# A mixture-of-experts block on one core: the split of the second weight matrix, the scaled bias and the resident residual are moved

## The chip, the cores and the metric

The kernel runs on one core of a Trainium2 chip. The metric is device time in microseconds (us) of one execution. A core has five engines that work side by side: TensorE (PE, matmuls), VectorE (DVE), ScalarE (ACT), GpSimd (POOL) and SyncE (SP, which here issues DMAs). They wait for each other only through semaphores.

## The reference

Four residual blocks follow each other on 4096 tokens of 256 features (4 sequences of 1024): a causal linear attention, a mixture of 16 experts, a Nystrom attention, and the same mixture again.

```python
x = x + attn_a(layernorm(x))       # linear attention, 16 heads
x = x + ffn(layernorm(x))          # mixture, weights w1, b1, w2, b2
x = x + attn_b(layernorm(x))       # Nystrom attention, 64 landmarks
x = x + ffn(layernorm(x))          # the same weights again
```

In a mixture the router picks 2 of 16 experts for each token, each expert takes at most 640 tokens, and computes

```python
h = gelu(packed[e] @ w1[e] + b1[e])        # 640 x 256 by 256 x 1024
expert_out = h @ w2[e] + b2[e]             # 640 x 1024 by 1024 x 256
out[token] += gate * expert_out[slot]
```

All is in float32.

## The kernel before, in words

Each of the four blocks is a stage with a barrier at its end; the two mixtures are the same function `experts` with the names `f_` and `g_`. The attention stages end by scattering each token's normalised row, with its gates, into the slots of its two experts in DRAM (`slots_dram`), and by writing the residual `x` to the DRAM target of the next mixture (L240, L1253, by SP), to which the mixture adds. The residual also has a buffer `x_tokens` of 32 tiles of 128 tokens in SBUF, which is allocated for the whole program; the Nystrom attention reads it back from the target with four DMAs (L1241), and its VectorE waits for all four (L1599).

A mixture goes over its 16 experts one after the other. To keep float32 accuracy, each operand of a product is split into a high part, rounded by ScalarE or VectorE to a reduced format (`_high`), and the rest (`_low` = value - high); three matmuls (high x high, high x low, low x high) then stand for one. One expert costs, on TensorE,

- first product: 8 chunks `c` of 128 hidden features, 12 matmuls of 320 columns each (L962 to L964). After chunks 1, 3 and 5 stand the transposes (L941) of the next expert's tokens;
- second product: 5 token tiles `t`, 8 chunks `c` each, 3 matmuls of 256 columns per chunk (L977 to L979), 120 in all. Tiles 0 and 1 do their chunks 0 to 6 first, and chunk 7 of both comes last; then tiles 2, 3 and 4 follow, two PSUM banks in turn, so that tile `t` waits until VectorE has read tile `t - 2` (L990).

Beside it ScalarE does the gelu of a chunk (L1009) and its high part `hT_high` (L1013), VectorE its low part `hT_low` (L1060, both sources in SBUF). VectorE also reads the transposed tokens out of PSUM (L1034 high, L1036 low), and makes each output tile `y` = PSUM x `weight` + `b2w` (L1072), where `b2w` is the bias `b2` times the gate of each token.

The weights of the next expert are prepared between these. `expert_w` stands in the profile for both `w1b` and `w2b`, the single buffers into which SP loads w1 and w2 (L785, L791), `f_e_w_high` and `f_e_w_low` for the split buffers of w1 and of w2. The order within an engine is that of the code in its `step`, where step `it` works on expert `it - 1` (`live(LM)`) and prepares expert `it` (`live(0)`):

- ScalarE: `w2_high` of expert `it - 1` (L1003, after the last matmul of the expert before, since `w2_high` has one buffer); gelus and high parts; `w1_high` of expert `it` (L1019).
- GpSimd: `w1_low` (L901) and `w2_low` (L903) of expert `it`; the five indirect DMAs that add the `y` tiles of expert `it - 1` to the target (L915), "the scatters" below; `b2w` of expert `it` (L923).
- VectorE: low parts of `h` and the transposed tokens; the five `y` tiles of expert `it - 1`; `placing` (L1044 to L1050: `gap`, `empty`, `row_at`, `weight`) of expert `it`.
- SP: loads of the tokens, w1 (once `w1_low` of the expert before is done), b2, and w2 (once `w2_low` of the expert before is done).

## Time and profile before

| | |
|---|---|
| time, median of 3 runs (lowest, highest) | 2407.66 us (2403.08, 2422.68) |
| profiled execution, its own time | 2412.61 us |
| its span, first to last instruction | 2410.8 us |
| mean granted TensorE clock | 0.915 |
| linear attention, first mixture, Nystrom attention, second mixture, roughly | 0 to 510, 510 to 1089, 1089 to 1833, 1833 to 2411 us |

The page gives the busy time of each engine, the costliest groups of instructions by source line, and who ended an engine's idle time before them. A granted clock of 1.00 is 2.4 GHz and one of 0.50 is 1.2 GHz; the two are the only levels that occur, so a mean between them says what share of a stretch ran at which. A timeline row gives start and duration of one instruction, or of several of one group in a row (xN), from the first's start to the last's end; in brackets the engine's idle time before it and what ended it.

### The profile page before, as it was taken

To read this page: it belongs to the slowest core of one execution; us is meant where nothing else is said; L and a number is where in the kernel's file an instruction comes from. 1 tells how busy PE (TensorE), PEld (TensorE's weight loads), DVE (VectorE), ACT (ScalarE), POOL (GpSimd) and SP (SyncE) were. 2 spreads that over 40 slices of the span, in tenths; PEclk is the share of its full clock that TensorE was granted. 3 is DMA by queue.
4 is the path that set the end of the run, shared out by engine and by line. 5 is a ranking of instruction groups with operands and counts; after the bars stand their busy time and mean duration, and the time that the engine had idled before them with its cause. 6 is when DMAs were issued, how large, how long until landed. Compare 5 with 4: busy or idle time off the path is not lost. (4 is left out here: it accounts for less than half of the span.)

```text
span 2410.8 us, 42820 instructions
## 1 busy us (share of the span) xinstructions
PE 2069.9 (86%) x16520; PEld 1848.1 (77%) x16520; DVE 1337.5 (55%) x2972; ACT 807.8 (34%) x1456; POOL 917.7 (38%) x663
## 2 busy tenths in 40 slices
PE   6999999749889989884998998988864899988987
PEld 5887878549889889874776876866754899888987
DVE  3676767425555555543467666566562554654553
ACT  1222222134344334432232333323223434443442
POOL 1222333345555556551001111211214555664654
PEclk8999999669999999997899999999986999998998
DMA  9300001134344344323000000000103434432432
GB/s 371 149 10 24 32 30 35 44 108 117 82 116 100 88 107 104 98 28 127 1 2 18 17 22 18 29 19 10 38 23 105 118 94 104 116 100 79 116 89 22
DMA packets 108520, 175.43 MB, mean 73 GB/s; under 512 B 13776, under 2 KB 89040, under 8 KB 106320
## 3 DMA queue, kind: packets, MB, share of 16 engines
q1 hardware_dynamic: 79184, 135.32, 16.2%
q0 software_dynamic: 29184, 38.03, 8.6%
q8 instruction: 102, 1.67, 0.3%
q14 instruction: 50, 0.41, 0.1%
HBM read 104.31 MB, written 69.01 MB: 72 GB/s over the span
## 5 line engine op out<-in xcount | busy, mean ns | idle before, releaser
L1060 DVE TENSOR_TENSOR f_e_hT_low<-f_e_h,f_e_hT_high 128x640 fp32r<-128x640 f32 x128 | 202.6, 1595 | 96.5 <-ACT f_e_hT_high L1013 94.6
L1060 DVE TENSOR_TENSOR g_e_hT_low<-g_e_h,g_e_hT_high 128x640 fp32r<-128x640 f32 x128 | 202.6, 1595 | 96.1 <-ACT g_e_hT_high L1013 94.2
L977 PE MATMUL psum<-f_e_w_high,f_e_hT_high 128*128 128x256 f32 x640 | 195.5, 305 | 55.4 <-DVE f_e_hT_low L1060 51.9
L977 PE MATMUL psum<-g_e_w_high,g_e_hT_high 128*128 128x256 f32 x640 | 195.9, 306 | 54.1 <-DVE g_e_hT_low L1060 50.6
L978 PE MATMUL psum<-g_e_w_low,g_e_hT_high 128*128 128x256 f32 x640 | 190.6, 298 | 0.0
L979 PE MATMUL psum<-g_e_w_high,g_e_hT_low 128*128 128x256 f32 x640 | 190.4, 298 | 0.0
L978 PE MATMUL psum<-f_e_w_low,f_e_hT_high 128*128 128x256 f32 x640 | 190.1, 297 | 0.0
L979 PE MATMUL psum<-f_e_w_high,f_e_hT_low 128*128 128x256 f32 x640 | 189.6, 296 | 0.0
L977 PEld LDWEIGHTS psum<-f_e_w_high,f_e_hT_high 128*128 128x128 f32 x640 | 131.8, 206 | 64.3 <-DVE f_e_hT_low L1060 57.5
L977 PEld LDWEIGHTS psum<-g_e_w_high,g_e_hT_high 128*128 128x128 f32 x640 | 132.0, 206 | 63.3 <-DVE g_e_hT_low L1060 56.4
L962 PE MATMUL psum<-f_e_tokT_high,f_e_w_high 128*128 128x320 f32 x512 | 162.9, 318 | 1.5 <-DVE f_e_tokT_low L1036 1.5
L962 PE MATMUL psum<-g_e_tokT_high,g_e_w_high 128*128 128x320 f32 x512 | 162.9, 318 | 1.5 <-issue 1.5
L964 PE MATMUL psum<-g_e_tokT_high,g_e_w_low 128*128 128x320 f32 x512 | 158.9, 310 | 0.0
L964 PE MATMUL psum<-f_e_tokT_high,f_e_w_low 128*128 128x320 f32 x512 | 158.9, 310 | 0.0
L963 PE MATMUL psum<-f_e_tokT_low,f_e_w_high 128*128 128x320 f32 x512 | 158.8, 310 | 0.0
L963 PE MATMUL psum<-g_e_tokT_low,g_e_w_high 128*128 128x320 f32 x512 | 158.8, 310 | 0.0
L903 POOL TENSOR_TENSOR f_e_w_low<-expert_w,f_e_w_high 128x2048 fp32r<-128x2048 f32 x16 | 73.6, 4598 | 197.7 <-ACT f_e_w_high L1003 197.7
L903 POOL TENSOR_TENSOR g_e_w_low<-expert_w,g_e_w_high 128x2048 fp32r<-128x2048 f32 x16 | 73.5, 4595 | 197.6 <-ACT g_e_w_high L1003 197.6
L915 POOL DMA_INDIRECT out<-g_e_y,g_e_row_at x80 | 131.1, 1638 | 30.3 <-issue 20.1
L915 POOL DMA_INDIRECT x_middle<-f_e_y,f_e_row_at x80 | 131.0, 1638 | 30.2 <-issue 20.0
L380 PEld LDWEIGHTS psum<-a_vaug,a_sc 128*128 128x128 f32 x1024 | 129.1, 197 | 15.8 <-issue 10.9
L978 PEld LDWEIGHTS psum<-g_e_w_low,g_e_hT_high 128*128 128x128 f32 x640 | 132.7, 207 | 0.0
(275 smaller groups left out, 5434.6 us busy)
## 6 DMA issues: line engine op xcount, KB each, us to landing
expert_w<-in_w SPq DMA_DIRECT2D x64, 1024.0 KB, 5.4
slots_dram<-a_zero SPq DMA_DIRECT2D x2, 10400.0 KB, 47.0
f_e_tok<-slots_dram SPq DMA_DIRECT2D x16, 650.0 KB, 6.7
g_e_tok<-slots_dram SPq DMA_DIRECT2D x16, 650.0 KB, 6.5
x_tokens<-in_x SPq DMA_DIRECT2D x4, 1024.0 KB, 10.5
x_middle<-x_tokens SPq DMA_DIRECT2D x8, 512.0 KB, 2.9
x_tokens<-x_middle SPq DMA_DIRECT2D x4, 1024.0 KB, 9.3
out<-x_tokens SPq DMA_DIRECT2D x8, 512.0 KB, 2.9
```

Source lines behind the costliest of these rows:

```text
L380: ins = pe.matmul(b_o[:, 17 * h:17 * h + 17], sc[:, 4 * g + j, :], vaug[:, q, h, :], start=False, stop=(h == NH - 1), skip_group_check=True)
L903: pool.tensor_tensor(w2_low[:, :, :], w2b[:, :, :], w2_high[:, :, :].bitcast(F32), ALU.subtract).then_inc(w2_split, 1)
L915: pool.indirect_dma_start(out=target[:, :], out_offset=bass.IndirectOffsetOnAxis(ap=row_at[:, v, t:t + 1], axis=0), in_=y[:, v, t, :], in_ ...
L962: pe.matmul(out, high, tokT_high[:, v, k, s], start=(k == 0), stop=False)
L963: pe.matmul(out, high, tokT_low[:, v, k, s], start=False, stop=False)
L964: ins = pe.matmul(out, low, tokT_high[:, v, k, s], start=False, stop=(k == KD - 1))
L977: pe.matmul(out, high, w2_high[:, c, :], start=(c == 0), stop=False)
L978: pe.matmul(out, high, w2_low[:, c, :], start=False, stop=False)
L979: ins = pe.matmul(out, low, w2_high[:, c, :], start=False, stop=(c == KF - 1))
L1060: dve.tensor_tensor(hT_low[:, c, :], h[:, c % RING, :], hT_high[:, c, :].bitcast(F32), ALU.subtract).then_inc(h_split, 1)
```

## The change

There are three edits, in the mixtures and around them.

1. `w2_high` and `w2_low` get two buffers each, used in turn. ScalarE now makes `w2_high` of expert `it` right behind `w1_high` of expert `it`, at the end of its step, and GpSimd's `w2_low` of that expert can so follow its `w1_low` at once. Both may go ahead once the expert two before is done with that buffer.
2. `b2w` is made by VectorE, with five TENSOR_SCALAR multiplications of 128x256 behind `placing`, in place of one GpSimd TENSOR_TENSOR of 128x1280 behind the scatters.
3. `x_tokens` is allocated by each attention stage for itself and is not in SBUF during the mixtures. The SP program of each attention stage now ends with a wait until its writes of `x` have landed. The Nystrom attention has one semaphore for each of its four loads of `x`, and waits for a load when its batch begins.

```diff
@@ linear_attention, SP
                     sp.dma_start(core.target[0][...], x[:, t:t + 4, :]).then_inc(core.target_filled, 16)
+                sp.wait_ge(core.target_filled, 16 * (NT // 4))
@@ experts
-        w2_high = B.sb(name + "e_w2_high", [P, KF, D], F32R)
-        w2_low = B.sb(name + "e_w2_low", [P, KF, D], F32R)
+        w2_high = B.sb(name + "e_w2_high", [P, 2, KF, D], F32R)
+        w2_low = B.sb(name + "e_w2_low", [P, 2, KF, D], F32R)
@@ experts, GpSimd
                         pool.wait_ge(w2_halved, g + 1)
-                        pool.tensor_tensor(w2_low[:, :, :], w2b[:, :, :], w2_high[:, :, :].bitcast(F32), ALU.subtract).then_inc(w2_split, 1)
+                        at_least(pool, y_psum, TS * (g - 1))
+                        pool.tensor_tensor(w2_low[:, u, :, :], w2b[:, :, :], w2_high[:, u, :, :].bitcast(F32), ALU.subtract).then_inc(w2_split, 1)
...
-                    if live(0):
-                        e, g = it, it + BEFORE
-                        pool.wait_ge(meta_ready, g + 1)
-                        pool.wait_ge(b2_loaded[u], 16 * (turn + 1 + BEFORE // 2))
-                        at_least(pool, y_ready, TS * g)
-                        pool.tensor_tensor(b2w[:, :, :], b2b[:, u:u + 1, :].to_broadcast([P, TS, D]),
-                                           weight[:, u, :].unsqueeze(2).to_broadcast([P, TS, D]), ALU.mult).then_inc(b2w_ready, 1)
@@ experts, ScalarE
                     if live(LM):
                         e, g, v = it - LM, it - LM + BEFORE, 1 - u
-                        act.wait_ge(w2_loaded, 16 * (g + 1))
-                        at_least(act, y_psum, TS * g)
-                        act.activation(w2_high[:, :, :], w2b[:, :, :], ACT.Copy).then_inc(w2_halved, 1)
...
                         act.activation(w1_high[:, :, :], w1b[:, :, :], ACT.Copy).then_inc(w1_halved, 1)
+
+                        act.wait_ge(w2_loaded, 16 * (g + 1))
+                        at_least(act, y_psum, TS * (g - 1))
+                        act.activation(w2_high[:, u, :, :], w2b[:, :, :], ACT.Copy).then_inc(w2_halved, 1)
@@ experts, VectorE, placing
                     dve.tensor_tensor(weight[:, u, :], gap[:, :], w1, ALU.add).then_inc(meta_ready, 1)
+                    dve.wait_ge(meta_ready, g + 1)
+                    dve.wait_ge(b2_loaded[u], 16 * (turn + 1 + BEFORE // 2))
+                    at_least(dve, y_ready, TS * g)
+                    for t in range(TS):
+                        ins = dve.tensor_scalar(b2w[:, t, :], b2b[:, u, :], weight[:, u, t:t + 1], None, ALU.mult)
+                    ins.then_inc(b2w_ready, 1)
@@ nystrom_attention, SP
+                for b in range(NB):
+                    tiles, rows = slice(BT * b, BT * b + BT), slice(P * BT * b, P * BT * b + P * BT)
+                    sp.dma_start(x[:, tiles, :], core.target[0][rows, :].rearrange("(t p) d -> p t d", p=P)).then_inc(x_here[b], 16)
...
+                sp.wait_ge(core.target_filled, 16 * 2 * (NT // 4))
@@ nystrom_attention, VectorE
-                        if i == 0:
-                            dve.wait_ge(S["x_here"], 16 * (NT // BT))
+                        if t == 0:
+                            dve.wait_ge(x_here[b], 16)
@@ build_program
-        core.x = B.sb("x_tokens", [P, core.NT, 256])
...
+            core.x = Buffers(nc, tokens).sb("x_tokens_a", [P, core.NT, 256])
...
+            core.x = Buffers(nc, tokens).sb("x_tokens_b", [P, core.NT, 256])
```

What this does to the order is best seen at three places of the first mixture. First GpSimd, from the start of the mixture (experts 0, 1 and 2). Before:

```order
L901 TENSOR_TENSOR f_e_w_low<-expert_w,f_e_w_high 128x2048
L903 TENSOR_TENSOR f_e_w_low<-expert_w,f_e_w_high 128x2048
L923 TENSOR_TENSOR f_e_b2w<-f_e_b,f_e_weight 128x1280
L901 TENSOR_TENSOR f_e_w_low<-expert_w,f_e_w_high 128x2048
L903 TENSOR_TENSOR f_e_w_low<-expert_w,f_e_w_high 128x2048
L915 DMA x_middle<-f_e_y,f_e_row_at 4736x256 x5
L923 TENSOR_TENSOR f_e_b2w<-f_e_b,f_e_weight 128x1280
```

and in the changed kernel:

```order
L902 TENSOR_TENSOR f_e_w_low<-expert_w,f_e_w_high 128x2048
L905 TENSOR_TENSOR f_e_w_low<-expert_w,f_e_w_high 128x2048
L902 TENSOR_TENSOR f_e_w_low<-expert_w,f_e_w_high 128x2048
L905 TENSOR_TENSOR f_e_w_low<-expert_w,f_e_w_high 128x2048
L917 DMA x_middle<-f_e_y,f_e_row_at 4736x256 x5
L902 TENSOR_TENSOR f_e_w_low<-expert_w,f_e_w_high 128x2048
```

The `b2w` row is gone; the rest keeps its order, but the second row of each pair no longer waits for a `w2_high` that comes a phase later.

ScalarE, end of one expert and start of the next. Before, L1019 is `w1_high` of the next expert and L1003 its `w2_high`:

```order
L1013 ACTIVATE f_e_hT_high<-f_e_h 128x640 x2
L1019 ACTIVATE f_e_w_high<-expert_w 128x2048
L1003 ACTIVATE f_e_w_high<-expert_w 128x2048
L1009 ACTIVATE f_e_h<-psum,expert_b 128x640 x2
L1013 ACTIVATE f_e_hT_high<-f_e_h 128x640
```

and in the changed kernel:

```order
L1005 ACTIVATE f_e_hT_high<-f_e_h 128x640 x2
L1011 ACTIVATE f_e_w_high<-expert_w 128x2048
L1015 ACTIVATE f_e_w_high<-expert_w 128x2048
L1001 ACTIVATE f_e_h<-psum,expert_b 128x640 x2
L1005 ACTIVATE f_e_hT_high<-f_e_h 128x640
```

The rows stand in the same order; what moves is the wait, since the second copy no longer has to wait for the last matmul of the second product.

VectorE, from the `y` tiles of one expert to the first low parts of the next. Before:

```order
L1072 SCALAR_TENSOR_TENSOR f_e_y<-psum,f_e_weight,f_e_b2w 128x256 x5
L1044 TENSOR_TENSOR f_e_gap<-f_e_tok 128x5
L1045 SCALAR_TENSOR_TENSOR f_e_empty<-f_e_tok,const 128x5
L1047 SCALAR_TENSOR_TENSOR f_e_gap<-f_e_tok,const,f_e_gap 128x5
L1048 SCALAR_TENSOR_TENSOR f_e_row_at<-f_e_tok,f_e_empty 128x5
L1050 TENSOR_TENSOR f_e_weight<-f_e_gap,f_e_tok 128x5
L1060 TENSOR_TENSOR f_e_hT_low<-f_e_h,f_e_hT_high 128x640 x2
```

and in the changed kernel:

```order
L1074 SCALAR_TENSOR_TENSOR f_e_y<-psum,f_e_weight,f_e_b2w 128x256 x5
L1040 TENSOR_TENSOR f_e_gap<-f_e_tok 128x5
L1041 SCALAR_TENSOR_TENSOR f_e_empty<-f_e_tok,const 128x5
L1043 SCALAR_TENSOR_TENSOR f_e_gap<-f_e_tok,const,f_e_gap 128x5
L1044 SCALAR_TENSOR_TENSOR f_e_row_at<-f_e_tok,f_e_empty 128x5
L1046 TENSOR_TENSOR f_e_weight<-f_e_gap,f_e_tok 128x5
L1051 TENSOR_SCALAR f_e_b2w<-f_e_b,f_e_weight 128x256 x5
L1062 TENSOR_TENSOR f_e_hT_low<-f_e_h,f_e_hT_high 128x640 x2
```

Five multiplications stand between `placing` and the first low part.

## Rows read from the trace of the kernel before

**Rows 1.** Page, part 1: busy us (share of span) xinstructions.

```profile
PE 2069.9 (86%) x16520; PEld 1848.1 (77%) x16520; DVE 1337.5 (55%) x2972; ACT 807.8 (34%) x1456; POOL 917.7 (38%) x663
```

**Rows 2.** Windows: length, busy us of PE, PEld, DVE, ACT, POOL, clock, DMA.

```profile
536.57:551.75 15.18, 14.61 (x122) 14.21 (x121) 4.88 (x9) 3.85 (x4) 4.60 (x1) 1.00 0.20 70
744.13:763.39 19.26, 16.54 (x122) 15.92 (x121) 11.04 (x9) 3.84 (x4) 8.13 (x3) 0.91 0.29 69
551.75:1046.42 494.67, 443.49 (x3167) 435.10 (x3166) 270.80 (x336) 210.12 (x252) 278.24 (x112) 0.94 0.37 97
1872.95:2367.40 494.45, 444.53 (x3166) 435.87 (x3165) 270.85 (x336) 210.08 (x252) 278.22 (x112) 0.94 0.37 97
```

**Rows 3.** Waits of PE between 551.8 and 1046.4 us: total, times, longest.

```profile
PE psum L977 <- DVE f_e_hT_low L1060: 48.3, 25, 4.5
```

**Rows 4.** Timeline of DVE, expert 6, end of the first product.

```profile
745.22 0.42 DVE L1036 TENSOR_TENSOR f_e_tokT_low<-psum,f_e_tokT_high 128x256 fp32r<-128x256 f32 x1
```

**Rows 5.** L1060 from 745.5 to 753.9 us: ns min/median/max, first and last start.

```profile
L1060 DVE TENSOR_TENSOR f_e_hT_low<-f_e_h,f_e_hT_high x2: 2598/3896/5193, 745.8 to 748.3; 128x640 fp32r<-128x640 f32 x2
```

**Rows 6.** Timeline of POOL over the same stretch and the next first product.

```profile
744.78 2.91 POOL L923 TENSOR_TENSOR f_e_b2w<-f_e_b,f_e_weight 128x1280 f32<-128x1280 f32 x1
748.25 4.57 POOL L901 TENSOR_TENSOR f_e_w_low<-expert_w,f_e_w_high 128x2048 fp32r<-128x2048 f32 x1 [0.56 <-ACT f_e_w_high L1019]
765.58 4.59 POOL L903 TENSOR_TENSOR f_e_w_low<-expert_w,f_e_w_high 128x2048 fp32r<-128x2048 f32 x1 [12.77 <-ACT f_e_w_high L1003]
770.33 1.97 POOL L915 DMA_INDIRECT x_middle<-f_e_y,f_e_row_at  x1 [0.15 <-issue]
```

**Rows 7.** Timeline of PE: expert 6's second product resumes; next expert's two products begin.

```profile
748.44 0.40 PE L977 MATMUL psum<-f_e_w_high,f_e_hT_high 128*128 128x256 f32 x1 [2.01 <-DVE f_e_hT_low L1060]
753.55 0.38 PE L977 MATMUL psum<-f_e_w_high,f_e_hT_high 128*128 128x256 f32 x1 [0.49 <-DVE f_e_hT_low L1060]
...
763.39 0.31 PE L962 MATMUL psum<-f_e_tokT_high,f_e_w_high 128*128 128x320 f32 x1
...
778.60 0.28 PE L977 MATMUL psum<-f_e_w_high,f_e_hT_high 128*128 128x256 f32 x1
```

**Rows 8.** Timeline of DVE, expert 0, end of its first product and second product.

```profile
538.22 1.56 DVE L1060 TENSOR_TENSOR f_e_hT_low<-f_e_h,f_e_hT_high 128x640 fp32r<-128x640 f32 x2
542.65 0.88 DVE L1072 SCALAR_TENSOR_TENSOR f_e_y<-psum,f_e_weight,f_e_b2w 128x256 f32<-128x256 f32 x2 [2.87 <-PE psum L979]
```

**Rows 9.** Timeline of POOL, expert 0's second product.

```profile
540.70 4.60 POOL L901 TENSOR_TENSOR f_e_w_low<-expert_w,f_e_w_high 128x2048 fp32r<-128x2048 f32 x1 [16.20 <-ACT f_e_w_high L1019]
```

**Rows 10.** Timeline of PE, second mixture: expert 0's second product, expert 1's first product.

```profile
1857.60 0.28 PE L977 MATMUL psum<-g_e_w_high,g_e_hT_high 128*128 128x256 f32 x1
...
1872.95 0.31 PE L962 MATMUL psum<-g_e_tokT_high,g_e_w_high 128*128 128x320 f32 x1
```

**Rows 11.** Timelines, expert 15: second product begins (PE), first `y` tiles (DVE).

```profile
1060.50 0.28 PE L977 MATMUL psum<-f_e_w_high,f_e_hT_high 128*128 128x256 f32 x1
...
1071.19 0.88 DVE L1072 SCALAR_TENSOR_TENSOR f_e_y<-psum,f_e_weight,f_e_b2w 128x256 f32<-128x256 f32 x2 [4.44 <-PE psum L979]
```

**Rows 12.** Timeline of DVE around the start of expert 7's first product.

```profile
764.72 0.17 DVE L1050 TENSOR_TENSOR f_e_weight<-f_e_gap,f_e_tok 128x5 f32<-128x5 f32 x1
768.65 2.21 DVE L1060 TENSOR_TENSOR f_e_hT_low<-f_e_h,f_e_hT_high 128x640 fp32r<-128x640 f32 x1 [3.76 <-ACT f_e_hT_high L1013]
```

**Rows 13.** One line's instructions: a TENSOR_SCALAR of the same size, ns min/median/max.

```profile
L608 DVE TENSOR_SCALAR a_xr<-x_tokens,a_mv,a_rstd x32: 404/407/414, 58.1 to 468.6; 128x256 f32 x24, 128x256 f32<-128x256 f32 x8
```

**Rows 14.** Timelines of ACT and SP, start of expert 7.

```profile
763.59 1.91 ACT L1003 ACTIVATE f_e_w_high<-expert_w 128x2048 fp32r<-128x2048 f32 x1 [15.42 <-PE psum L979]
...
770.21 0.38 SPq L791 DMA_DIRECT2D expert_w<-in_w  x1
```

**Rows 15.** Page, part 6: the loads of w1 and w2: KB each, us to landing.

```profile
expert_w<-in_w SPq DMA_DIRECT2D x64, 1024.0 KB, 5.4
```

**Rows 16.** Timeline of DVE, start of the Nystrom attention.

```profile
1108.92 0.23 DVE L657 CAST n_r_strict<-const 128x128 bf16<-128x128 f32 x1 [27.95 <-DMA n_bias_r<-in_rb]
```

More of the change, by code:

```diff
@@ L976, in product @@
                             high, low = hT_high[:, c, s], hT_low[:, c, s]
-                            pe.matmul(out, high, w2_high[:, c, :], start=(c == 0), stop=False)
-                            pe.matmul(out, high, w2_low[:, c, :], start=False, stop=False)
-                            ins = pe.matmul(out, low, w2_high[:, c, :], start=False, stop=(c == KF - 1))
+                            pe.matmul(out, high, w2_high[:, v, c, :], start=(c == 0), stop=False)
+                            pe.matmul(out, high, w2_low[:, v, c, :], start=False, stop=False)
+                            ins = pe.matmul(out, low, w2_high[:, v, c, :], start=False, stop=(c == KF - 1))
                         return ins
@@ L1148, in nystrom_attention @@
         routing = Routing(core, B, "n_", 1)
-        names = ("loaded made x_here ln_chain rstd_ready xln_ready xlnT_psum xlnT_ready qk_psum v_psum qk_ready v_ready sums_ready "
+        names = ("loaded made ln_chain rstd_ready xln_ready xlnT_psum xlnT_ready qk_psum v_psum qk_ready v_ready sums_ready "
                  "q_moved q_blk_ready k_blk_ready s2_psum s2_chain s2_shifted e2_ready k_ready kT_psum kT_ready "
@@ L1157, in nystrom_attention @@
         S["xr_kept"] = core.xn_kept[1]
+        x_here = [B.sem(f"n_x_here{b}") for b in range(NB)]
         ident = cst[:, C_IDENT:C_IDENT + P]
@@ L1239, in _ @@
             def _(sp):
-                for t in range(0, NT, BT):
-                    sp.dma_start(x[:, t:t + BT, :], core.target[0][P * t:P * t + BT * P, :].rearrange("(t p) d -> p t d", p=P)).then_inc(S["x_here"], 16)
+                for b in range(NB):
+                    tiles, rows = slice(BT * b, BT * b + BT), slice(P * BT * b, P * BT * b + P * BT)
+                    sp.dma_start(x[:, tiles, :], core.target[0][rows, :].rearrange("(t p) d -> p t d", p=P)).then_inc(x_here[b], 16)
                 for dst, src in ((wqk, wqkT), (wv, wvT), (wo, woT), (rw, rwT)):
```

## The prediction, made before the changed kernel was run

> **What bounds the kernel now.** I read the page's engine totals first: TensorE is busy 86% of the span, the next engine, VectorE, 55% [rows 1]. So time is to be won where TensorE stands still or runs slowly, and the change touches mainly the two mixtures. There the windows count 494.67 us in the first and 494.45 us in the second for experts 1 to 14, 35.3 us per expert, at a mean granted clock of 0.94 [rows 2]. The waits then name who holds TensorE up: in those 494.67 us it waits 48.3 us before L977, the second product, for the low part of `h` by VectorE (L1060) [rows 3].
>
> Why is that low part late? It is 0.82 us of work (expert 0 makes two in 1.56 us [rows 8]), but in expert 6 the last two, chunks 6 and 7, take 2.60 and 5.19 us [rows 5]. The GpSimd rows lie exactly over them: `b2w` from 744.78 to 747.69 and `w1_low` from 748.25 to 752.82 [rows 6]. Chunk 6, started at 745.8, ends just after `b2w` does; chunk 7, started at 748.3, ends about 0.7 us after `w1_low` does [rows 5, 6]. So while GpSimd runs a TENSOR_TENSOR, this VectorE instruction, which reads two SBUF operands, gets nothing done. Chunk 7 would have been over before `w1_low` began, had `b2w` not first pushed it behind. TensorE pays with two gaps, 2.0 and 0.5 us of its own idle time [rows 7], and, after the first, with the clock: over expert 6's second product it is granted 0.91, that is 0.09 x 19.26 / 0.5 = 3.5 us at 1.2 GHz, which costs 1.7 us [rows 2].
>
> The trace holds its own control. Expert 0 has its `b2w` made long before, so nothing lies over its chunks 6 and 7, which end at 539.8; `w1_low` starts at 540.70 [rows 8, 9]. Its second product takes 15.18 us at clock 1.00, that of expert 6 19.26 us [rows 2]. The first product of an expert in steady state takes 778.60 - 763.39 = 15.21 us [rows 7]. In it TensorE is the bound, and the change removes nothing from it.
>
> **The change part by part.**
>
> *`b2w` from GpSimd to VectorE.* GpSimd loses 2.91 us per expert [rows 6], and with it what covered chunks 6 and 7. They then end at about 745.8 + 2 x 0.8 = 747.4 on expert 6's clock, 0.8 us before `w1_low` at 748.25 (expert 0 has 0.9 us) [rows 5, 6, 8, 9]. VectorE gains five TENSOR_SCALAR of 128x256. The nearest row of that size has 0.41 us [rows 13], so 2.0 us per expert. The trace has none with a tensor gate as its only operand, so I bound it by nothing and by 0.41 us each. They lie between `placing`, whose last row ends at 764.9, and the first low part at 768.65, in front of which VectorE is idle for 3.76 us [rows 12]: hidden, with 1.7 us left. If the cover were gone, the low part of chunk 0 would be late, and that has cost TensorE nothing so far: the instruction now takes 2.21 us in place of 0.8 under `w2_low` [rows 6, 12], and the first product still takes 15.21 us. I count 0, both for steady state and for the start.
>
> The Trainium skill (VectorE: DVE Perf Modes, section "Mode 2×_2P — use both read ports for one tensor") says that a float32 `tensor_scalar` from SBUF to SBUF can make two results per cycle. By its cycle counts I estimate 0.29 us each, 1.4 us in all, against 2.0 us by the row; the row, 0.404 to 0.414 us in 32 cases, doesn't show that speed [rows 13]. Either stays under the 3.76 us.
>
> *`w2_high` and `w2_low` one expert ahead.* ScalarE's copy of 1.91 us moves from the start of an expert (763.59, waiting 15.42 us for TensorE) to just behind `w1_high`, at about 748.2 [rows 6, 14]; there ScalarE has nothing to do. Its next gelu, which stood behind the copy, then waits only for TensorE. GpSimd's 4.59 us follow `w1_low` directly, at 752.8 to 757.4 instead of 765.58 [rows 6]. That takes the load off chunk 0 (worth nothing, above), but lays 4.6 us more over the `y` tiles of the second product. I price these at 0: in expert 0 the first two `y` tiles start at 542.65, in the middle of `w1_low` (540.70 to 545.30), and take 0.88 us together, 0.44 each [rows 8, 9]; and L1036, which like them reads PSUM and one SBUF tensor, takes its 0.42 us under `b2w` [rows 4, 6]. Behind the second split wait the five scatters. They would start at 757.4, earlier than now (770.33) [rows 6], and most of them beside the second product. SP's load of w2 waits for `w2_low` of the expert before, so it can go out as soon as b2 is loaded, at about 764.2 in place of 770.21; with 5.4 us to land it is there before 770, and ScalarE wants it some 9 us later [rows 14, 15]. The load is so never what is waited for.
>
> *The residual.* The new waits of SP stand behind writes that are issued long before the routing and the scatters of the stage end: 0. The finer wait for `x` in the Nystrom attention frees nothing, since VectorE cannot start there before all small loads are in, and the last of these, behind the four loads of `x` in the same queue, is what releases it at 1108.92 [rows 16]: 0, bounded above by the 1 to 2 us that a change in the order of landing might give or take.
>
> *The sum.* Steady state for one expert is first product plus a second product like expert 0's. First mixture: 15.21 + 15.18 = 30.39 us. Second mixture: its own expert 0 has 1872.95 - 1857.60 = 15.35 [rows 10], so 30.56 us. Experts 1 to 14 of both: 14 x (30.39 + 30.56) = 853.3 us, against 494.67 + 494.45 = 989.1 now: 135.8 us less. Expert 0 stays. Expert 15 has its first `y` tile 1071.19 - 1060.50 = 10.69 us after its second product begins, expert 0 has 542.65 - 536.57 = 6.08 [rows 2, 8, 11]: 4.6 us less, in both mixtures 9.2. Together 145.0 us. The profiled execution has a span of 2410.8 us and a time of 2412.6, so the forecast is 2412.6 - 145.0 = 2267.6 us. The median before is 5 us lower than the profiled execution. That difference I don't subtract in full, since what is removed is just what varies (gaps and their clock); the forecast is **2267 us**, 5.8% under the median.
>
> **Rivals.**
>
> *The clock stays at 0.94.* If the low clock in the second product is not the effect of the 2 us gap but of something else, 28 experts keep 1.7 us each: 2267 + 49 = 2316 us. Against it stands expert 0, with the same matmuls and two small gaps, at 1.00 [rows 2]. 6%.
>
> *The gap stays.* The 0.8 us between chunk 7 and `w1_low` are thin: if VectorE is late by more, from a multiplication or a scatter beside it, chunk 7 is caught again. Then 4.08 us per expert stay, and the time is about 2400 us: no change. Against it: nothing is added between chunk 3 and chunk 7, and expert 0 kept 0.9 us. 3%.
>
> *The `y` tiles are caught, and the kernel is slower.* `w1_low` and `w2_low` now lie one behind the other from 4.1 to 13.3 us after the second product begins (748.25 and 757.4 less 744.13), and the first `y` tile is wanted at 6.1. TensorE needs it for tile 2. If GpSimd held VectorE off here as it does for L1060, until `w1_low` ends, the stall would be 2.6 us, until `w2_low` ends 7.2 us, each with 1.7 us of clock: 34.7 or 39.3 us per expert against 35.3, for 28 experts 2395 or 2525 us. From a stall of 3.2 us on the change loses. Against it are the 0.44 us of expert 0's tiles under `w1_low` [rows 8, 9]. The Trainium skill (SBUF — State Buffer, section "Who interferes with whom") draws the line where the rows do: two SBUF inputs contend with a GpSimd instruction that reads SBUF, one doesn't. The rows that show it are few, and none is under `w2_low`. 3%.
>
> *More than forecast,* if the 0.57 us of expert 0's second product in which TensorE isn't busy (15.18 less 14.61 [rows 2]) also go: 28 x 0.57 = 16 us, 2251 us. 3%.
>
> **How the numbers follow.** The forecast has 85% with its neighbourhood, 2256 to 2282 us: 0.2 us per expert either way is 6 us, and the other two stages may differ by some 5 us from one execution to the next, as the three times (2403 to 2423) allow. The range reaches half of the way to the clock rival, for a low clock in some experts only: 2254 to 2294 us. A measurement tells about 1% from no change here. Faster by more than 1% (below 2384): forecast, clock rival, more than forecast, 94%. Within 1%: 3%. Slower: 3%.
>
> **What would show it.** Right: every L1060 at about 0.82 us, none over 1; PE's wait before L977 for it down from 48 us to about 5 per mixture; a granted clock of 1.00 from expert 1 to 15; periods of 30.4 us; `y` tiles all at 0.48 us; the five multiplications over before the first low part. Wrong: a wait of PE for `y` over 0.5 us, dips of the clock with no gap before them, or PE waiting for `w1_low`, `w2_low` or a load.

## The result and the profile after

The changed kernel takes 2286.83 us (median of 4 runs, 2280.64 to 2296.99); the ratio to the kernel before is 0.949, with a 95% interval of 0.942 to 0.955. The ratio leaves out a fourth execution of the kernel before, a slow one of 2484.24 us. Set beside the kernel before twice more, the changed kernel had 2292.59 us and a ratio of 0.951 (0.939 to 0.964), and 2276.26 us and 0.939 (0.936 to 0.943). The forecast was 2267 us in a range of 2254 to 2294, with 85% on 2256 to 2282: the median lies in the range and outside that neighbourhood. The profiled execution took 2287.35 us, which is 19.7 us over the 2267.6 of the sum.

The page's totals of the changed kernel, to be held against [rows 1]:

```profile
PE 2038.3 (89%) x16520; PEld 1815.9 (79%) x16520; DVE 1192.4 (52%) x3132; ACT 807.0 (35%) x1456; POOL 831.3 (36%) x631
```

The windows of expert 6's second product and of experts 1 to 14 of both mixtures, as in [rows 2] (length, busy us of PE, PEld, DVE, ACT, POOL, granted clock, DMA share, GB/s):

```profile
735.24:750.46 15.22, 14.73 (x123) 14.33 (x122) 4.89 (x9) 5.66 (x5) 10.72 (x3) 1.00 0.21 69
568.12:993.18 425.06, 418.15 (x3166) 412.20 (x3165) 200.17 (x406) 209.78 (x252) 239.88 (x98) 1.00 0.44 113
1821.49:2246.80 425.31, 418.48 (x3167) 412.48 (x3166) 199.82 (x406) 209.75 (x252) 240.01 (x98) 1.00 0.44 113
```

That is 30.36 and 30.38 us per expert where it was 35.3, at full clock throughout. GpSimd is busy 10.7 of the 15.2 us of a second product, 70% of it where it was 42% [rows 2], and TensorE loses nothing by that: with `w2_low` left out of the second product (the bias alone, below) an expert takes as long. What TensorE waits for in the first of these windows, as in [rows 3]:

```profile
PE psum L972 <- DVE f_e_hT_low L1062: 3.6, 14, 0.3
PE psum L972 <- DVE f_e_y L1074: 3.3, 14, 0.3
```

48.3 us have become 3.6. The reason stands in the low parts and the `y` tiles, each line's count, then ns min/median/max, first and last start. In before the longest low part took 5.2 us [rows 5]; now all 256 of them are alike, and so are the `y` tiles:

```profile
L1062 DVE TENSOR_TENSOR f_e_hT_low<-f_e_h,f_e_hT_high x128: 812/824/827, 542.9 to 1009.7; 128x640 fp32r<-128x640 f32 x128
L1062 DVE TENSOR_TENSOR g_e_hT_low<-g_e_h,g_e_hT_high x128: 812/824/827, 1796.2 to 2263.3; 128x640 fp32r<-128x640 f32 x128
...
L1074 DVE SCALAR_TENSOR_TENSOR f_e_y<-psum,f_e_weight,f_e_b2w x80: 473/483/486, 559.0 to 1022.7; 128x256 f32<-128x256 f32 x80
```

The timelines of VectorE (first two) and GpSimd for expert 6, which answer to [rows 4, 6] (the first product begins at 720.0, the second at 735.2):

```profile
736.91 1.56 DVE L1062 TENSOR_TENSOR f_e_hT_low<-f_e_h,f_e_hT_high 128x640 fp32r<-128x640 f32 x2
741.26 0.88 DVE L1074 SCALAR_TENSOR_TENSOR f_e_y<-psum,f_e_weight,f_e_b2w 128x256 f32<-128x256 f32 x2 [2.79 <-PE psum L974]
...
739.39 4.60 POOL L902 TENSOR_TENSOR f_e_w_low<-expert_w,f_e_w_high 128x2048 fp32r<-128x2048 f32 x1 [11.84 <-ACT f_e_w_high L1011]
743.95 4.61 POOL L905 TENSOR_TENSOR f_e_w_low<-expert_w,f_e_w_high 128x2048 fp32r<-128x2048 f32 x1
748.71 1.56 POOL L917 DMA_INDIRECT x_middle<-f_e_y,f_e_row_at  x1 [0.15 <-issue]
```

Chunks 6 and 7 end at 738.5, 0.9 us before `w1_low`. The two `y` tiles at 741.26 and the tile at 744.96 run under the GpSimd splits at their ordinary 0.48 us.

### The profile page after: what moved, and what is told of

It reads as the page before. It is cut to its first block and busy times, and to the rows that moved or that the text cites. A ratio compares the mean times of both kernels' runs of the same rounds, so it can differ in the third digit from the quotient of the medians.

```text
span 2285.6 us, 43030 instructions
## 1 busy us (share of the span) xinstructions
PE 2038.3 (89%) x16520; PEld 1815.9 (79%) x16520; DVE 1192.4 (52%) x3132; ACT 807.0 (35%) x1456; POOL 831.3 (36%) x631
## 5 line engine op out<-in xcount | busy, mean ns | idle before, releaser
L972 PE MATMUL psum<-g_e_w_high,g_e_hT_high 128*128 128x256 f32 x640 | 182.8, 286 | 8.0 <-DVE g_e_y L1074 4.0
L972 PE MATMUL psum<-f_e_w_high,f_e_hT_high 128*128 128x256 f32 x640 | 182.6, 285 | 8.0 <-DVE f_e_hT_low L1062 4.1
L1001 ACT ACTIVATE f_e_h<-psum,expert_b 128x640 f32<-128x640 f32 x128 | 101.9, 796 | 241.8 <-PE psum L959 241.8
L1001 ACT ACTIVATE g_e_h<-psum,expert_b 128x640 f32<-128x640 f32 x128 | 101.9, 796 | 241.2 <-PE psum L959 241.2
L973 PE MATMUL psum<-g_e_w_low,g_e_hT_high 128*128 128x256 f32 x640 | 179.3, 280 | 0.0
L974 PE MATMUL psum<-g_e_w_high,g_e_hT_low 128*128 128x256 f32 x640 | 179.3, 280 | 0.0
L973 PE MATMUL psum<-f_e_w_low,f_e_hT_high 128*128 128x256 f32 x640 | 179.2, 280 | 0.0
L1062 DVE TENSOR_TENSOR f_e_hT_low<-f_e_h,f_e_hT_high 128x640 fp32r<-128x640 f32 x128 | 103.9, 822 | 89.1 <-ACT f_e_hT_high L1005 87.0
L1062 DVE TENSOR_TENSOR g_e_hT_low<-g_e_h,g_e_hT_high 128x640 fp32r<-128x640 f32 x128 | 103.9, 822 | 88.4 <-ACT g_e_hT_high L1005 86.3
L381 PEld LDWEIGHTS psum<-a_vaug,a_sc 128*128 128x128 f32 x1024 | 133.9, 203 | 16.2 <-issue 11.3
L381 PE MATMUL psum<-a_vaug,a_sc 128*128 128x17 f32 x1024 | 134.5, 265 | 0.8 <-DVE a_sc L503 0.8
```

The lines of the kernel that those rows point to most:

```text
L381: ins = pe.matmul(b_o[:, 17 * h:17 * h + 17], sc[:, 4 * g + j, :], vaug[:, q, h, :], start=False, stop=(h == NH - 1), skip_group_check=True)
L972: pe.matmul(out, high, w2_high[:, v, c, :], start=(c == 0), stop=False)
L973: pe.matmul(out, high, w2_low[:, v, c, :], start=False, stop=False)
L974: ins = pe.matmul(out, low, w2_high[:, v, c, :], start=False, stop=(c == KF - 1))
L1001: act.activation(h[:, c % RING, :].rearrange("p (a b) -> p a b", a=2), psum[:, 2 * (c % 2):2 * (c % 2) + 2, 0:HALF], ACT.Gelu, bias=b1b[:, ...
L1062: dve.tensor_tensor(hT_low[:, c, :], h[:, c % RING, :], hT_high[:, c, :].bitcast(F32), ALU.subtract).then_inc(h_split, 1)
```

## The experiments

Eleven kernels were run in three series, the changed kernel in two of them. The four kernels with an added GpSimd instruction and the kernel before (again) have one execution each, which is the profiled one. Totals carry little here: executions of one and the same kernel differ by up to 4% in these series (before: 2392 to 2477 us in one of them); in the profiles it is almost wholly the clock in the two attention stages, which the last experiment of this section takes up. So the readings rest on the mixtures. The length of an expert repeats to 0.05 us in the three profiles of the changed kernel, and within 0.6 us in the kernels whose mixtures are those of before (35.04 to 35.60). The table gives, for each profile, when the first mixture's matmuls begin, the mean length of experts 1 to 14 in both mixtures, and the time from the start of expert 15 to the start of the second mixture, which is the Nystrom attention and its surroundings.

| profile | first mixture begins | us per expert | expert 15 to second mixture |
|---|---|---|---|
| before | 519.5 | 35.33, 35.32 | 794.2 |
| before, again | 518.2 | 35.04, 35.20 | 796.3 |
| changed | 535.7 | 30.36, 30.38 | 796.4 |
| changed, again | 580.4 | 30.37, 30.38 | 788.9 |
| changed, third | 537.8 | 30.33, 30.35 | 800.7 |
| bias alone | 578.3 | 30.33, 30.37 | 789.3 |
| double buffers alone | 590.6 | 30.93, 30.89 | 792.0 |
| residual alone | 567.7 | 35.60, 35.33 | 801.0 |
| residual resident | 549.9 | 30.35, 30.35 | 799.1 |
| GpSimd dose 128x640 | 590.4 | 30.92, 30.95 | 802.2 |
| GpSimd dose 128x1280 | 537.4 | 33.09, 33.07 | 798.2 |
| GpSimd dose 128x1450 | 540.9 | 34.88, 34.91 | 801.7 |
| GpSimd MEMSET 128x3400 | 525.2 | 30.35, 30.38 | 801.1 |
| three banks | 582.6 | 29.30, 29.30 | 802.3 |

**The bias alone.** The kernel before with one edit:

```diff
@@ GpSimd
-                        pool.tensor_tensor(b2w[:, :, :], ...).then_inc(b2w_ready, 1)
@@ VectorE, behind placing
+                    for t in range(TS):
+                        ins = dve.tensor_scalar(b2w[:, t, :], b2b[:, u, :], weight[:, u, t:t + 1], None, ALU.mult)
+                    ins.then_inc(b2w_ready, 1)
```

> The kernel before with one edit: b2w is made by VectorE behind placing. The second weight matrix keeps one buffer and the residual stays resident. Theory (GpSimd's b2w pushes the low part of chunk 6 back, so that chunk 7 falls under w1_low): this edit alone takes all of it, L1060 of chunks 6 and 7 take 0.82 us, experts 1 to 14 take 30.4 us each, ratio to before 0.94 to 0.955. Chunk 0 still takes 2.2 us under w2_low, at no cost. Rival (the split of w2 one expert ahead is what frees the second product, and b2w alone is half of it): 32 to 34 us per expert, ratio 0.97 to 0.99.

Measured: 30.33 and 30.37 us per expert, 2282.73 us, ratio 0.946 (0.916 to 0.976). The interval of the ratio is too wide to tell theory from rival, but the 30.3 us per expert aren't: the rival asked for 32 to 34. The chunks 6 and 7 take 0.82 us. This edit alone takes all that the whole change takes; the rival is out. One part of the expectation was wrong: chunk 0 does not take 2.2 us. The five multiplications are caught in its place. Below is the line of `b2w` and of the low parts over the first mixture, and then the timeline of VectorE and GpSimd in expert 6:

```profile
L1048 DVE TENSOR_SCALAR f_e_b2w<-f_e_b,f_e_weight x80: 339/353/4735, 580.8 to 1042.4; 128x256 f32<-128x256 f32 x80
...
L1059 DVE TENSOR_TENSOR f_e_hT_low<-f_e_h,f_e_hT_high x128: 808/818/827, 585.3 to 1051.8; 128x640 fp32r<-128x640 f32 x128
...
764.72 5.29 DVE L1048 TENSOR_SCALAR f_e_b2w<-f_e_b,f_e_weight 128x256 f32<-128x256 f32 x3
769.93 0.81 DVE L1059 TENSOR_TENSOR f_e_hT_low<-f_e_h,f_e_hT_high 128x640 fp32r<-128x640 f32 x1
...
764.65 4.62 POOL L903 TENSOR_TENSOR f_e_w_low<-expert_w,f_e_w_high 128x2048 fp32r<-128x2048 f32 x1 [8.57 <-ACT f_e_w_high L996]
```

Here `w2_low` still stands in the first product, and one multiplication per expert takes 4.7 us under it (30 of 160), although it has one SBUF tensor as input (the gate is a scalar per partition). The low part of chunk 0 is 2.2 us late for that, and TensorE doesn't notice. With the second edit `w2_low` is gone from there.

**The double buffers alone** (with the residual off chip). The changed kernel with `b2w` back on GpSimd:

```diff
@@ VectorE, behind placing
-                    for t in range(TS):
-                        ins = dve.tensor_scalar(b2w[:, t, :], ...)
-                    ins.then_inc(b2w_ready, 1)
@@ GpSimd, behind the scatters
+                        pool.tensor_tensor(b2w[:, :, :], ...).then_inc(b2w_ready, 1)
```

> The changed kernel with its second edit taken back: b2w is made by GpSimd behind the scatters again, w2 keeps two buffers, the residual is off chip. The scatters now end 7.6 us after the first product begins, so b2w would run from about 7.8 to 10.7 us, over the low parts of chunks 1 and 2 and not over 6 and 7 (16.9 to 18.5). Theory (what matters is only whether a GpSimd TENSOR_TENSOR lies over chunks 6 and 7): one L1062-like low part per expert takes 2 to 3 us, chunks 6 and 7 take 0.82, experts 1 to 14 take 30.4 us, as with either edit alone. Rival (b2w on GpSimd costs wherever it lies, since the low parts after it are late too): 31 to 33 us per expert.

Measured: 30.93 and 30.89 us per expert (2330.46 us; in its profile the first mixture begins late, so the total says little). Chunks 6 and 7 are free here too, because the scatters, and `b2w` behind them, now come early. Of the 5.0 us per expert, this edit takes 4.4. The remaining 0.55 us lie between theory and rival: `b2w`, at 784.59 in expert 6, falls over the low part of chunk 1, the transposed tokens behind it on VectorE are read late, and TensorE waits for them once per expert, so that the first product takes 15.74 us in place of 15.21. Timelines of VectorE and GpSimd in expert 6, then the waits of TensorE over experts 1 to 14:

```profile
785.10 3.10 DVE L1063 TENSOR_TENSOR f_e_hT_low<-f_e_h,f_e_hT_high 128x640 fp32r<-128x640 f32 x1 [1.38 <-ACT f_e_hT_high L1012]
...
784.59 2.91 POOL L925 TENSOR_TENSOR f_e_b2w<-f_e_b,f_e_weight 128x1280 f32<-128x1280 f32 x1
...
PE psum L943 <- DVE f_e_tokT_low L1039: 4.3, 14, 0.3
```

So the gains of the two edits don't add: 5.0 and 4.4 us alone, 5.0 together. Each takes the same 2.9 us of `b2w` away from chunks 6 and 7.

**The residual alone, and the change without it.** The kernel before with the third edit, and the changed kernel with `x_tokens` allocated for the whole program and the old waits:

```diff
-        core.x = B.sb("x_tokens", [P, core.NT, 256])
+            core.x = Buffers(nc, tokens).sb("x_tokens_a", [P, core.NT, 256])
```

> The kernel before with one edit: the residual's buffer is allocated per attention stage, with the waits of SP and the finer waits for x; the mixtures are untouched. The changed kernel lost 16 us in the linear attention and 7 us in the Nystrom attention against before, in stretches of low clock. Theory A (those stretches come and go from one execution to the next): ratio to before 0.995 to 1.005, and the first mixture starts as often early (520 us) as late (535 us) in before and here. Theory B (where the buffer lies, or the waits, costs that time): 15 to 25 us slower, ratio 1.006 to 1.010, and the first mixture starts at 535 us.

> The changed kernel with its third edit taken back: the residual is resident, SP and VectorE wait as before; w2 keeps two buffers and b2w is on VectorE. Theory A (chance): equal to the changed kernel run beside it within 0.5%. Theory B (the off-chip residual costs 20 us): 15 to 25 us faster than the changed kernel, near 2267 us, ratio to before 0.939 to 0.943 where the changed kernel has 0.949.

Measured: the residual alone leaves the mixtures at 35.60 and 35.33 us per expert; 2466.74 us against 2438.33 of before beside it, where single executions of before reach 2476. The change without it has 30.35 us per expert, 2298.1 us, ratio 0.947 (0.926 to 0.968), against 2292.59 us and 0.951 (0.939 to 0.964) for the changed kernel beside it. The mixtures are untouched by the edit, as expected. Its effect on the total isn't settled. By the medians the residual alone is 1.2% slower than before, outside theory A, but six executions of it spread from 2403 to 2502 us; the change without the edit is 0.2% slower than the changed kernel by the medians and 0.5% faster by the ratios to before, with intervals of 2% and 1% about these. That excludes neither theory.

The traces say more of the waits than the totals. From the last matmul of the linear attention to the first of the mixture pass 42.5 us in before (477.0 to 519.5) and 42.1 us in the changed kernel (493.6 to 535.7), and from the last of the Nystrom attention to the first of the second mixture 42.0 and 42.1 us, so SP's new waits cost nothing. What differs is the clock in the attention stages. With the residual resident the first mixture begins at 518.2 to 578.3 us in four profiles, with it off chip at 525.2 to 590.6 in ten: the two overlap, and an effect of 10 or 20 us in so wide a spread can be neither shown nor excluded. Nor does the double buffer need the edit: with the residual resident the program fits in SBUF as well.

> The changed kernel again, beside the others on one chip. Mixtures as in its first profile: 30.35 us per expert and clock 1.00. Theory A: the first mixture starts at another time than 535.7 us, somewhere between 517 and 540, and the time goes with it. Theory B: it starts at 535 to 537 us again.

Measured: 30.37 us per expert again, and the first mixture begins at 580.4 us where it began at 535.7. In a third profile it is 537.8. So theory B is out, and the 580.4 lies far outside the 517 to 540 of theory A too.

**Is it the lock of GpSimd?** The decisive step of the prediction was that a GpSimd TENSOR_TENSOR holds off the low part. Four kernels, one of them at the end of this part, add to the changed one a GpSimd instruction on a buffer of its own, at the time where `b2w` had been (`fill` is set to zero once; no result depends on it):

```diff
@@ GpSimd, behind the scatters
+                    if live(0) and it >= 1:
+                        pool.wait_ge(h_made, KF * (it + BEFORE) + KF)
+                        pool.tensor_tensor(fill[:, 0, :], fill[:, 1, :], fill[:, 1, :], ALU.mult)
```

> The changed kernel with one GpSimd instruction more per expert, which no result depends on: a TENSOR_TENSOR 128x1280 on a buffer of its own (2.9 us, as b2w had), released when the gelu of chunk 7 is done, 16.2 us after the first product begins. Theory (GpSimd's TENSOR_TENSOR holds off a VectorE instruction with two SBUF inputs): chunk 6 (wanted at 16.9) waits until 19.1, chunk 7 or 6 falls under w1_low and takes 4 to 5 us, experts take 34 to 39 us, and the low clock comes back: 2390 to 2460 us. Rival (it was b2w as such, its data or its semaphores): 30.4 us per expert, no change.

> As the run with the full dose, with a TENSOR_TENSOR of 128x640 (1.45 us), over at about 17.7 us. Theory (a delay only, and the catching by w1_low is a threshold): chunk 6 takes 1.6 us and ends at 18.6, chunk 7 begins at 18.6, before w1_low at 19.3, and w1_low waits for it or runs into it without holding it: 30.4 to 31.5 us per expert, far less than half of the full dose. Rival (cost in proportion): 32.5 us per expert.

> As the run with the full dose, but the GpSimd instruction is a MEMSET of 128x3400, of the same length (2.9 us by the 2.27 us of the MEMSET of 128x2600 at the start), that reads nothing. Theory (the two share the way by which SBUF is read): chunks 6 and 7 take 0.82 us, 30.4 us per expert. Rival (any GpSimd work on SBUF holds VectorE off): as with the full dose, 34 to 39 us. The Trainium skill (SBUF — State Buffer, section "Who interferes with whom") says that a VectorE instruction with two SBUF inputs doesn't contend with a GpSimd instruction that only writes.

Measured, with 128x640 (1.25 us): chunk 6 takes 1.36 us, 0.54 more than without, and an expert 30.9 us, 0.57 more. TensorE's gap before chunk 6 is 0.8 us, and the clock stays at 1.00 in all 28 experts. With 128x1280: 33.1 us per expert and 2368.93 us. The two low parts in expert 6 (ns min/median/max), then GpSimd, then the second products of experts 6 and 7:

```profile
L1069 DVE TENSOR_TENSOR f_e_hT_low<-f_e_h,f_e_hT_high x2: 812/1617/2422, 753.0 to 755.4; 128x640 fp32r<-128x640 f32 x2
...
752.43 2.32 POOL L924 TENSOR_TENSOR f_e_fill<-f_e_fill 128x1280 f32<-128x1280 f32 x1 [11.61 <-ACT f_e_h L1008]
755.48 5.14 POOL L904 TENSOR_TENSOR f_e_w_low<-expert_w,f_e_w_high 128x2048 fp32r<-128x2048 f32 x1 [0.73 <-ACT f_e_w_high L1018]
...
751.35:769.70 18.35, 16.30 (x123) 15.88 (x122) 6.48 (x9) 5.65 (x5) 15.79 (x6) 0.91 0.26 66
784.91:801.61 16.70, 14.64 (x123) 14.23 (x122) 6.48 (x9) 5.65 (x5) 14.45 (x5) 1.00 0.22 66
```

The expectation failed in its size: the dose took 2.3 us, not the 2.9 of `b2w`, and ended early enough for chunk 7 to start, at 755.4, just before `w1_low`. It was then `w1_low` that took 5.14 us in place of 4.60: the hold works the other way as well. The two windows show what the 2.7 us per expert are. In both TensorE waits 1.8 us before chunk 6, 1.6 more than without the dose. That alone gives 16.7 us (8 of the 28 experts); where the clock falls after the gap, it is 18.2 to 18.5 us (20 of 28).

The MEMSET of 2.94 us lies over both chunks and does nothing, 30.35 and 30.38 us per expert:

```profile
725.77 1.56 DVE L1069 TENSOR_TENSOR f_e_hT_low<-f_e_h,f_e_hT_high 128x640 fp32r<-128x640 f32 x2
...
725.16 2.94 POOL L924 MEMSET f_e_fill<- 128x3400 f32 x1 [8.75 <-ACT f_e_h L1008]
```

So it isn't any GpSimd work on SBUF that the low parts wait for; what a TENSOR_TENSOR does and a MEMSET doesn't is to read SBUF. (A GpSimd instruction of another kind that reads wasn't run.) That is what the Trainium skill states (SBUF — State Buffer, section "Who interferes with whom"): a VectorE instruction with two SBUF inputs contends with a GpSimd instruction that reads, not with one that only writes; the trace agrees with both halves, 5.19 us [rows 5] and 0.82 us here. A last dose, a little longer, was to put chunk 7 behind `w1_low` again:

> As the run with the full dose, with a TENSOR_TENSOR of 128x1450. The one of 128x1280 took 2.32 us, ended 18.6 us after the first product begins, and let chunk 7 start at 19.2, 0.1 us before w1_low: 33.1 us per expert. This one takes 2.6 us and ends at 18.9, as b2w did in before (18.8). Theory (threshold): chunk 6 ends after w1_low has begun, chunk 7 takes 5.2 us, first y tile at 24.5 to 30, 34.5 to 36 us per expert. Rival (cost in proportion to the dose): 33.5 us.

Measured: 34.88 and 34.91 us per expert, 2427.88 us; the theory holds. Expert 6, as above:

```profile
L1069 DVE TENSOR_TENSOR f_e_hT_low<-f_e_h,f_e_hT_high x2: 2701/3946/5191, 764.5 to 767.2; 128x640 fp32r<-128x640 f32 x2
...
763.95 2.60 POOL L924 TENSOR_TENSOR f_e_fill<-f_e_fill 128x1450 f32<-128x1450 f32 x1 [12.52 <-ACT f_e_h L1008]
766.99 4.67 POOL L904 TENSOR_TENSOR f_e_w_low<-expert_w,f_e_w_high 128x2048 fp32r<-128x2048 f32 x1 [0.44 <-ACT f_e_w_high L1018]
```

0.3 us more of GpSimd work cost 1.8 us per expert; this is [rows 5] made again, to 2.70 and 5.19 us. It isn't chunk 7 alone: the first gap is 2.1 us now, the low clock follows in all 28 experts, and TensorE has a second gap before chunk 7, of 0.5 us in 22 experts (19.3 to 19.5 us) and of 2.0 us in 6 (20.8 to 21.0 us). The window of experts 1 to 14:

```profile
573.24:1061.56 488.32, 443.96 (x3167) 434.95 (x3166) 287.44 (x406) 209.60 (x252) 285.94 (x114) 0.95 0.40 99
```

**Three banks.** An attempt at a faster kernel: the two small waits of the second product, 0.9 us of TensorE time per expert with what follows from them, are removed.

```diff
+        Y_BANK = [4, 5, 0, 4, 5]
...
+                    at_least(pe, y_ready, TS * (g - 1) + 3)
...
-                        product(t, range(KF - 1))
+                        product(t, range(KF - 2))
...
-                        product(t, [KF - 1]).then_inc(y_psum, 1)
+                        product(t, [KF - 2, KF - 1]).then_inc(y_psum, 1)
+                    pe.wait_ge(h_made, KF * g + KF - 1)
...
-                        at_least(pe, y_ready, TS * g + t - 1)
+                        if t > 2:
+                            at_least(pe, y_ready, TS * g + t - 2)
```

> An attempt at a faster kernel, the changed one with two small gaps of the second product taken away: chunks 6 and 7 of tiles 0 and 1 both come last, so that TensorE reaches chunk 6 later, and tile 2 goes to a bank of the first product instead of waiting for tile 0 to be read. Expected: 30.36 less 0.5 and 0.4 us, about 29.5 us per expert, 26 us in all, ratio 0.986 to 0.990 to the changed kernel. Rival (VectorE is late for another chunk instead, or the next expert's first product waits for tile 2): 30 us or more per expert.

> The changed kernel once more, for comparison with the three-bank version on the same chip: 30.36 us per expert, clock 1.00 in the mixtures; the start of the first mixture anywhere from 517 to 591 us.

Measured: 29.30 us per expert, 1.05 less than the changed kernel, and in the window of experts 1 to 14 TensorE is busy all the time, at full clock:

```profile
613.97:1024.12 410.15, 410.15 (x3166) 409.87 (x3165) 200.82 (x406) 210.14 (x252) 237.40 (x99) 1.00 0.46 118
```

But the totals don't show the 33 us that 32 experts give: 2288.74 us (2266.02 to 2320.68, 6 runs), ratio to before 0.942 (0.936 to 0.947), beside 2276.26 us (2270.70 to 2294.32, 6 runs) and 0.939 for the changed kernel. The total was expected at 0.986 to 0.990 of the changed kernel, and is 1.005 of it by the medians. The granted clock over the whole execution was 0.897 to 0.921 in its six runs and 0.923 to 0.934 in those of the changed kernel, while in the one profile the mixtures have 1.00, the linear attention 0.78 and the Nystrom attention 0.88 (0.86 and 0.88 in the changed kernel's beside it): there the time is lost in the linear attention, whose code is the same. Whether six against six is chance or has to do with the kernel isn't settled. The version is better where it was changed and is not shown to be better as a whole.

**The linear attention's clock.**

> The kernel before, one more profile. The first mixture began at 519.5 us in its first profile, at 525 to 591 us in seven profiles of kernels whose linear attention is the same code. Theory A (that stage's clock comes and goes by itself): in before too the mixture can begin late, somewhere between 520 and 590 us. Theory B (only the changed kernels begin late): 519 to 521 us again. The mixtures: 35.3 us per expert, with 60 to 75 us of low clock each.

Measured: 518.2 us, 2408.37 us, 35.04 and 35.20 us per expert. By itself this speaks for theory B. Against it stands the kernel with the bias alone, whose instructions up to the first mixture are those of before, and in which the mixture begins at 578.3 us. Two windows from 120 to 180 us show what happens, before (again) first and the changed kernel (again) second:

```profile
120.00:180.00 60.00, 59.97 (x447) 49.70 (x447) 42.23 (x135) 17.25 (x58) 13.05 (x24) 1.00 0.03 10
```

```profile
120.00:180.00 60.00, 60.00 (x271) 48.87 (x271) 24.49 (x76) 11.07 (x36) 8.02 (x15) 0.59 0.03 10
```

By the trace TensorE is busy all 60 us in both, but with 447 matmuls at full clock (2.4 GHz) in one and 271 at a mean of 0.59 in the other, which is the lower level of 1.2 GHz for most of the window. The stage stayed in this second way of running from about 80 to 240 us in the one, and the other doesn't enter it. What sends it there wasn't found.

## Why the prediction was right, and where its 20 us are

*What bounds the kernel, and the control in expert 0.* Right. Expert 0 stood for what the others would become: 30.39 and 30.56 us forecast, 30.36 and 30.38 measured. Experts 1 to 14 came to 850.4 us against a sum of 853.3. Expert 6 stood less well for the others of before. Its second product takes 19.26 us, while 35.33 us per expert less 15.21 leave 20.1. In 18 of the 28 experts chunks 6 and 7 are held as in expert 6 [rows 5]. In 6, chunk 7 starts just ahead of `w1_low` and takes 0.81 us, as under the dose of 128x1280. In 4 it is chunk 5 that `b2w` holds off and chunk 6 that `w1_low` does, and the second product takes 23.3 to 24.6 us. Expert 5, VectorE, then GpSimd, in the kernel before:

```profile
705.53 4.28 DVE L1060 TENSOR_TENSOR f_e_hT_low<-f_e_h,f_e_hT_high 128x640 fp32r<-128x640 f32 x1 [0.86 <-ACT f_e_hT_high L1013]
...
706.22 2.90 POOL L923 TENSOR_TENSOR f_e_b2w<-f_e_b,f_e_weight 128x1280 f32<-128x1280 f32 x1
```

Here are the longest waits of [rows 3], 4.5 us, which the prediction doesn't explain. Its sum isn't touched, since it took the whole windows; its rival "the gap stays" is. At 4.08 us per expert that rival gives 2267 + 28 x 4.08 = 2381 us and not "about 2400"; with the 135.8 us of the sum it gives 2403.

*The lock.* Right, and shown by the doses and the MEMSET: a TENSOR_TENSOR on GpSimd, not `b2w` as such. It is a wait without a semaphore, other than the description of the engines ahead of the prediction has it, and so it shows in the length of the VectorE instruction and in no wait of VectorE's. Its price is in proportion to the delay as long as that is small (0.54 us more in chunk 6 cost 0.57 us per expert), and has two steps on top: the clock after a longer gap, and chunk 7 under `w1_low`.

*The clock.* Right in the mixtures: with the 2 us gap the low clock went, 0.94 to 1.00, and with the gap of the longest dose it came back, 0.95. The clock rival is out. The gap alone doesn't settle it, though: after gaps of 1.8 us the clock fell in 20 of 28 experts and after gaps of 0.8 us in none. Before (again) kept it in two experts after 2.0 us. Where it fell the second product was 1.6 us longer, against the 1.7 of the prediction.

*`b2w` on VectorE at no cost.* Right in the sum, wrong in the size. It was costed by the row, 0.41 us each [rows 13]; measured are 0.349 us at the median, 0.333 at the least, and up to 0.64:

```profile
721.77 1.73 DVE L1051 TENSOR_SCALAR f_e_b2w<-f_e_b,f_e_weight 128x256 f32<-128x256 f32 x5 [0.23 <-DVE f_e_weight L1046]
725.30 0.83 DVE L1062 TENSOR_TENSOR f_e_hT_low<-f_e_h,f_e_hT_high 128x640 fp32r<-128x640 f32 x1 [1.81 <-ACT f_e_hT_high L1005]
```

Five take 1.73 us here; the idle time left in front of the first low part is 1.81 us, where 1.7 was forecast. The two results per cycle of the Trainium skill (VectorE: DVE Perf Modes, section "Mode 2×_2P — use both read ports for one tensor") gave an estimate of 0.29 us; the measured time lies between that and the row. That one multiplication per expert took 4.7 us under a GpSimd TENSOR_TENSOR (bias alone) fits the same section, by which this mode reads through both ports.

*The `y` tiles under two splits.* Right: 0.473 to 0.486 us in all 160, under `w2_low` too. The rival that would have made the kernel slower didn't occur.

*The scatters.* Wrong in place: "most of them beside the second product". The first starts 1.7 us before the second product ends (748.71), and four of the five run in the next first product. The prediction's own numbers say so: 757.4 is 1.9 us before 744.13 + 15.18, and a scatter takes 2 us [rows 6]. It made no difference, since TensorE waits for none of them.

*The load of w2.* Right: it is issued at 751.73, 1.3 us after expert 7 began. In before it was issued at 770.21, 6.8 us after expert 7 began [rows 7, 14]. It comes 5.5 us earlier in its expert now.

*The residual.* Right for the waits, which cost nothing at the end of either attention stage; the Nystrom attention still begins when the last small load is in, 28.02 us after VectorE's last work for 27.95 [rows 16]. Whether the place of the buffer acts on the clock of the attention stages is open.

*More than forecast.* The rival priced the two small gaps of a second product at 0.57 us by TensorE's busy time. They stayed, and three banks shows that they were worth 1.05 us.

*The sum.* Its 19.7 us error is not in a term of the mixtures. The first mixture began 16.2 us later than in the profile of before, from expert 15 to the second mixture it took 6.7 us more than 794.2 - 4.6, and the mixtures gave 3.1 us more than forecast: 16.2 + 6.7 - 3.1 = 19.8. The part of the range that stood for the other stages was "some 5 us from one execution to the next", and it is this that was mis-sized: the start of the first mixture alone spreads over 72 us in 14 profiles (518.2 to 590.6). The mistake was to read three runs of before, 2403 to 2423 us, as the spread of a stage. That 2286.83 us lies in the range is in part luck: the range was wide at its upper end for a low clock in some experts, which didn't occur.

## What to carry to other kernels

When VectorE instructions of one line have two durations, look at what GpSimd does at that moment: here a TENSOR_TENSOR of GpSimd stopped a VectorE instruction with two SBUF inputs altogether. What counts is whether it lies over the one that TensorE waits for, and 0.3 us of GpSimd work decided it here. An expert at the edge of the loop that lacks the disturbance forecast the loop without it to 0.2 us; look through all of them before one is taken for the loop as it is. Two edits that remove the same collision don't add up, and a total that swings by itself is no judge between them: count the changed stretch.

## What the hardware showed that was not expected

- The hold works both ways: with the dose of 128x1280, `w1_low` took 5.14 us in place of 4.60 behind a VectorE low part of 0.81 us that had started just before it. But to start first isn't always enough: chunk 5 of expert 5 in before had begun 0.7 us ahead of `b2w`, and took 4.28 us.
- A TENSOR_SCALAR with one SBUF input and an SBUF output took 4.7 us under a GpSimd TENSOR_TENSOR where it takes 0.35 at the median (bias alone), while SCALAR_TENSOR_TENSOR of PSUM and one SBUF tensor took 0.473 to 0.486 us in all 160 cases of the changed kernel.
- In the linear attention the granted clock was 0.59 over 60 us in which the trace has TensorE busy for all 60. To be busy by the trace was not enough to hold the full clock there.
- After one and the same gap of 1.8 us the clock fell in 20 experts and held in 8.
